# A hybrid transformer block: projections of the attention in three terms of the rounded format, residual tokens loaded into the routed rows, settling for two groups at a time

**Profile.** One profiled execution on the slowest core, in us unless ns is written; L12 is line 12 of the kernel. 1 busy time (PEld: TensorE's weight loads), 2 busy tenths in 40 slices (PEclk: granted clock), 3 DMA queues, 4 the chain that ended last, 5 costly groups with the idle time before them and its releaser, 6 DMA issues. The chain is left out here.

```text
span 3156.4 us, 54412 instructions
## 1 busy us (share of the span) xinstructions
PE 2827.4 (90%) x20256; PEld 2086.0 (66%) x20256; DVE 1754.0 (56%) x3600; ACT 1553.8 (49%) x2715; POOL 1659.9 (53%) x1998
## 2 busy tenths in 40 slices
PE   5999999999999999499997369999999689599998
PEld 2455555555555555389997358788887678489997
DVE  1557767767767767344443644656656447334443
ACT  3666666666666664145443254544445155245443
POOL 5556666666666661267775703030303047567775
PEclk9999999999999998699999589999999889699999
DMA  4741111111111101145442640514242178445442
GB/s 145 214 143 35 35 35 35 35 35 35 35 35 35 35 33 47 59 158 181 154 156 83 204 145 22 167 44 147 65 124 87 58 236 264 149 166 165 168 147 89
DMA packets 216871, 331.48 MB, mean 105 GB/s; under 512 B 37207, under 2 KB 125401, under 8 KB 215120
## 3 DMA queue, kind: packets, MB, share of 16 engines
q1 hardware_dynamic: 195920, 274.18, 28.6%
q0 software_dynamic: 16384, 45.99, 3.8%
q10 hardware_dynamic: 4352, 8.39, 0.8%
HBM read 206.70 MB, written 126.44 MB: 106 GB/s over the span
## 5 line engine op out<-in xcount | busy, mean ns | idle before, releaser
L397 POOL TENSOR_SCALAR a_e<-a_e 128x512 f32<-128x512 f32 x640 | 404.0, 631 | 114.5 <-ACT a_e L706 64.4
L706 ACT ACTIVATE a_e<-a_ps 128x512 f32<-128x512 f32 x640 | 330.2, 604 | 229.6 <-PE a_ps L498 229.0
L925 DVE TENSOR_TENSOR a_weight<-a_ps,keep 128x512 int32<-128x512 int32 x640 | 396.6, 682 | 83.0 <-PE a_ps L523 83.0
L1131 PE MATMUL e_ps<-e_w_halves,e_hT 128*128 128x256 f32 x3072 | 376.1, 284 | 0.0
L1131 PEld LDWEIGHTS e_ps<-e_w_halves,e_hT 128*128 128x128 f32 x3072 | 370.6, 192 | 0.2
L1116 PE MATMUL e_ps<-e_rowsT,e_w_halves 128*128 128x512 f32 x1536 | 360.4, 394 | 4.2 <-DVE e_rowsT L1164 4.2
L700 ACT ACTIVATE a_weight<-a_weight 128x2048 f32<-128x2048 f32 x160 | 305.4, 1909 | 106.2 <-DVE a_weight L925 106.2
L1151 ACT ACTIVATE e_ps<-e_ps,e_b 128x512 f32<-128x512 f32 x256 | 169.5, 662 | 372.9 <-PE e_ps L1116 359.7
L1116 PEld LDWEIGHTS e_ps<-e_rowsT,e_w_halves 128*128 128x128 f32 x1536 | 290.4, 191 | 64.6 <-issue 5.0
L1170 DVE TENSOR_TENSOR e_hT<-e_ps,e_hT 128x512 fp32r<-128x512 f32 x256 | 176.9, 691 | 214.8 <-ACT e_hT L1153 214.8
L1437 POOL TENSOR_TENSOR s_tbd<-s_qv,head_of 128x384 f32<-128x384 f32 (+1 forms) x48 | 47.6, 1022 | 470.7 <-ACT s_qv L1680 470.3
(11 more groups left out here) (244 smaller groups left out, 5482.3 us busy)
## 6 DMA issues: line engine op xcount, KB each, us to landing
e_w<-in_w SPq DMA_DIRECT2D x64, 1024.0 KB, 10.5
rows<-a_row SPq DMA_DIRECT2D x8, 4128.0 KB, 30.7
e_rows<-rows SPq DMA_DIRECT2D x32, 1032.0 KB, 5.1
s_hb<-hT SPq DMA_DIRECT2D x64, 512.0 KB, 4.1
yT<-s_yts SPq DMA_DIRECT2D x64, 256.0 KB, 2.4
o_yT<-yT SPq DMA_DIRECT2D x16, 1024.0 KB, 7.2
a_x<-in_x SPq DMA_DIRECT2D x16, 512.0 KB, 4.6
a_xres<-in_x SPq DMA_DIRECT2D x16, 512.0 KB, 4.3
```

Source lines behind the costliest of these rows:

```text
L397: pool.tensor_scalar(unit, unit, HIGH, LOW, ALU.min, ALU.max).then_inc(clip_step, 1)
L706: act.activation(e_ring[:, G % E_RING, r, :], ps[:, unit_no["E", n, g, r] % BANKS, :], ACT.Exp, scale=0.25).then_inc(exp_done, 1)
L925: dve.tensor_tensor(w_ring[:, G % W_RING, r, :].bitcast(I32), ps[:, unit_no["W", n, g, r] % BANKS, :].bitcast(I32), keep[:, KEEP[g % 5], : ...
L1131: last = pe.matmul(ps[:, 6 + t % 2, 0:D], hT[:, a, j, t * P:(t + 1) * P], w2_halves[:, b, j, :], start=((a, b, j) == terms[0]), stop=((a, ...
```

**Timings so far.**

| | us |
|---|---|
| time, median of 3 runs | 3153.87 (3153.81 to 3155.76) |
| time of the profiled execution | 3158.15 |
| span of the profiled execution | 3156.4 |
| PE busy in the span | 2827.4 (90%) |
| DVE busy | 1754.0 (56%) |
| POOL busy | 1659.9 (53%) |
| ACT busy | 1553.8 (49%) |

**Reference program.**

```python
x = x + attention(layernorm(x))      # 16 heads of 16
x = x + ffn(layernorm(x))            # 16 experts, top one, capacity 512
x = x + state_space(layernorm(x))    # begins with an RMS norm
x = x + ffn(layernorm(x))

def attention(x):
    q, k, v = split(x @ w_qkv.T)
    k_y = x @ w_ky.T
    L, L_y = q @ k.T / 4, q @ k_y.T / 4              # per head
    agg = sum(exp(clip(L_y, -15, 15)) * mask) + EPS
    r = log(abs(L) + EPS) - log(agg + EPS)
    w = softplus(r) * mask
    out = (w / (sum(w) + EPS)) @ v
    return out @ w_proj.T
```

**Modification.**

- Projections (`ky`, `q`, `k`, `v`): weights and turned tokens are each split into a high part, rounded to float32r, and a low part, the rest. A product is now the sum of three: high by high, high by low, low by high. The weights are split once, by ScalarE (high) and VectorE (low), out of a buffer of the exponentials' ring. The turned tokens are split in every batch: ScalarE copies the high part and VectorE subtracts it to get the low part. The reader of `xT` in the table becomes VectorE.
- Residual tokens are loaded straight into the row buffer in which the sum is made, and the wait for this buffer to be free moves from VectorE to the loading queue.
- The turned heads and the turned second tokens (`oT`, `zT`) share one buffer with the raw queries, with waits to match.
- `settle` computes its factors for two groups in one chain of GpSimd operations, with eight input buffers in place of four.

The diff, without most of its unchanged lines:

```diff
@@ -153,7 +153,7 @@
-    USES = {-8: (("xT", 0, "ACT"), ("xT", 1, "ACT")), -7: (("ky", 0, "ACT"),), -5: (("q", 0, "ACT"),),
+    USES = {-8: (("xT", 0, "DVE"), ("xT", 1, "DVE")), -7: (("ky", 0, "ACT"),), -5: (("q", 0, "ACT"),),
@@ -193,16 +193,14 @@
-        w_sb = sb("a_w", [P, DC, 3 * D])
-        wky_sb = sb("a_wky", [P, DC, D])
+        w_halves = sb("a_w_halves", [P, 2, DC * 4 * D], F32R)
...
-        x_res = sb("a_xres", [P, TILES, D])
...
-        xnT = sb("a_xnT", [P, DC, SEQ])
+        xn_halves = sb("a_xn_halves", [P, 2, DC, SEQ], F32R)
@@ -229,7 +227,6 @@
-        zT = sb("a_zT", [P, DC, SEQ])
@@ -246,10 +243,22 @@
-        oT = xnT
+        oT = zT = qraw
+        w_whole = e_ring[:, 0].rearrange("p r n -> p (r n)")
+        def w_qkv(w):
+            return w[:, 0:DC * 3 * D].rearrange("p (c n) -> p c n", c=DC)
+        def w_ky(w):
+            return w[:, DC * 3 * D:].rearrange("p (c n) -> p c n", c=DC)
+        TERMS = [(a, b, k) for a, b in ((0, 0), (0, 1), (1, 0)) for k in range(DC)]
...
+        weights_split = sem("weights_split")
+        xn_high = sem("xn_high")
@@ -344,12 +353,12 @@
-            sp.dma_start(w_sb[:, :, :], wqkv.rearrange("(c p) n -> p c n", p=P)).then_inc(weights_in, 16)
-            sp.dma_start(wky_sb[:, :, :], wky.rearrange("(c p) n -> p c n", p=P)).then_inc(weights_in, 16)
+            sp.dma_start(w_qkv(w_whole), wqkv.rearrange("(c p) n -> p c n", p=P)).then_inc(weights_in, 16)
+            sp.dma_start(w_ky(w_whole), wky.rearrange("(c p) n -> p c n", p=P)).then_inc(weights_in, 16)
...
-            sp.dma_start(x_res[:, :, :], x_t[0]).then_inc(xres_loaded, 16)
+            sp.dma_start(row[:, 0, :, D:2 * D], x_t[0]).then_inc(xres_loaded, 16)
@@ -371,9 +380,15 @@
+                    sp.dma_start(x1_t[n], row[:, n % 2, :, D:2 * D]).then_inc(x1_stored[n % 2], 16)
+                    if n == 0:
+                        sp.wait_ge(rows_filled, START + 16 * ROW_PIECES)
+                        sp.wait_ge(later_filled, START + 16 * LATER_PIECES)
+                    if 0 < n < BATCH - 1:
+                        sp.wait_ge(scattered[(n + 1) % 2], 16 * TILES * ((n + 1) // 2))
+                        sp.wait_ge(x1_stored[(n + 1) % 2], START + 16 * ((n + 1) // 2))
...
-                        sp.dma_start(x_res[:, :, :], x_t[n + 1]).then_inc(xres_loaded, 16)
-                    sp.dma_start(x1_t[n], row[:, n % 2, :, D:2 * D]).then_inc(x1_stored[n % 2], 16)
+                        sp.dma_start(row[:, (n + 1) % 2, :, D:2 * D], x_t[n + 1]).then_inc(xres_loaded, 16)
@@ -533,20 +548,23 @@
+                if n == 0:
+                    pe.wait_ge(weights_split, START + 2)
...
-                w, col = (wky_sb, 0) if kind == "ky" else (w_sb, D if kind == "k" else 0)
-                for k in range(DC):
-                    last = pe.matmul(out, w[:, k, col + half * P:col + half * P + P], xnT[:, k, :],
-                                     start=(k == 0), stop=(k == DC - 1))
+                w, col = (w_ky, 0) if kind == "ky" else (w_qkv, D if kind == "k" else 0)
+                for a, b, k in TERMS:
+                    last = pe.matmul(out, w(w_halves[:, a])[:, k, col + half * P:col + half * P + P], xn_halves[:, b, k, :],
+                                     start=((a, b, k) == TERMS[0]), stop=((a, b, k) == TERMS[-1]))
...
-                    for k in range(DC):
-                        last = pe.matmul(out[:, i * D:(i + 1) * D], xnT[:, k, t * P:(t + 1) * P],
-                                         w_sb[:, k, 2 * D:3 * D], start=(k == 0), stop=(k == DC - 1))
+                    for a, b, k in TERMS:
+                        last = pe.matmul(out[:, i * D:(i + 1) * D], xn_halves[:, b, k, t * P:(t + 1) * P],
+                                         w_qkv(w_halves[:, a])[:, k, 2 * D:3 * D],
+                                         start=((a, b, k) == TERMS[0]), stop=((a, b, k) == TERMS[-1]))
@@ -674,12 +692,15 @@
+            act.wait_ge(weights_in, START + 80)
+            act.activation(w_halves[:, 0, :], w_whole, ACT.Copy).then_inc(weights_split, 1)
+            def tokens_high(n, i):
+                filled(act, "xT", n, i)
+                act.activation(xn_halves[:, 0, i, :], ps[:, bank_of("xT", n, i), :], ACT.Copy).then_inc(xn_high, 1)
...
-                if kind == "xT":
-                    filled(act, "v", n - 1, 1)
-                    filled(act, "proj", n - 3, 1)
-                    dst = xnT[:, i, :]
-                elif kind == "ky":
+                if kind == "ky":
@@ -707,7 +728,9 @@
-                        if reader == "ACT":
+                        if kind == "xT":
+                            tokens_high(n, i)
+                        elif reader == "ACT":
@@ -820,7 +843,10 @@
-                if kind == "k":
+                if kind == "xT":
+                    dve.wait_ge(xn_high, START + DC * n + i + 1)
+                    dve.tensor_tensor(xn_halves[:, 1, i, :], src, xn_halves[:, 0, i, :], ALU.subtract).then_inc(dve_read, 1)
+                elif kind == "k":
@@ -857,8 +883,8 @@
-                    if n + 2 < BATCH:
-                        filled(dve, "v", n + 2, 1)
+                    filled(dve, "logits", n - 1)
+                    dve.wait_ge(q_ready, START + DC * min(n + 3, BATCH))
@@ -871,17 +897,12 @@
-                        if n == 1:
-                            dve.wait_ge(rows_filled, START + 16 * ROW_PIECES)
-                            dve.wait_ge(later_filled, START + 16 * LATER_PIECES)
-                        if n >= 2:
-                            dve.wait_ge(scattered[n % 2], 16 * TILES * (n // 2))
-                            dve.wait_ge(x1_stored[n % 2], START + 16 * (n // 2))
...
-                    dve.tensor_tensor(row[:, n % 2, 2 * i:2 * i + 2, D:2 * D], src.rearrange("p (t d) -> p t d", t=2),
-                                      x_res[:, 2 * i:2 * i + 2, :], ALU.add).then_inc(dve_read, 1)
+                    tokens = row[:, n % 2, 2 * i:2 * i + 2, D:2 * D]
+                    dve.tensor_tensor(tokens, src.rearrange("p (t d) -> p t d", t=2), tokens, ALU.add).then_inc(dve_read, 1)
...
+                    dve.wait_ge(q_ready, START + DC * min(n + 4, BATCH))
@@ -936,6 +957,10 @@
+                        if n == 0:
+                            dve.wait_ge(weights_split, START + 1)
+                            dve.tensor_tensor(w_halves[:, 1, :], w_whole, w_halves[:, 0, :], ALU.subtract)\
+                               .then_inc(weights_split, 1)
@@ -1192,7 +1217,7 @@
-    XS, SETS = 4, 4
+    XS, SETS, PAIR = 8, 4, 2
@@ -1247,20 +1272,22 @@
-            for g in range(groups):
-                mean, var = mv[:, g % XS, :, 0], mv[:, g % XS, :, 1]
-                pool.wait_ge(mv_ready, START + g + 1)
-                link(pool.tensor_scalar(veps[:, :], var, LN_EPS, None, ALU.add))
-                link(pool.tensor_tensor(rstd[:, :], veps[:, :], c["power"][:, :], ALU.pow))
-                link(pool.tensor_tensor(square[:, :], var, rstd[:, :], ALU.mult))
-                link(pool.tensor_tensor(square[:, :], square[:, :], rstd[:, :], ALU.mult))
-                link(pool.tensor_scalar(square[:, :], square[:, :], EPS, None, ALU.add))
-                link(pool.tensor_tensor(scale[:, g % XS, :], square[:, :], c["power"][:, :], ALU.pow))
-                pool.tensor_tensor(scale[:, g % XS, :], scale[:, g % XS, :], rstd[:, :], ALU.mult)\
-                    .then_inc(scale_ready, 1)
-                link(pool.tensor_tensor(lowered[:, :], mean, rstd[:, :], ALU.mult))
-                pool.tensor_scalar(gain[:, g, :], rstd[:, :], 1.0, None, ALU.add)
-                link(pool.tensor_scalar(shift[:, g, :], lowered[:, :], -1.0, None, ALU.mult))
+            power = c["power"][:, :].unsqueeze(1).broadcast_to([P, PAIR, TILES])
+            for g in range(0, groups, PAIR):
+                of, now = slice(g % XS, g % XS + PAIR), slice(g, g + PAIR)
+                mean, var = mv[:, of, :, 0], mv[:, of, :, 1]
+                pool.wait_ge(mv_ready, START + g + PAIR)
+                link(pool.tensor_scalar(veps[:, :, :], var, LN_EPS, None, ALU.add))
+                link(pool.tensor_tensor(rstd[:, :, :], veps[:, :, :], power, ALU.pow))
+                link(pool.tensor_tensor(square[:, :, :], var, rstd[:, :, :], ALU.mult))
+                link(pool.tensor_tensor(square[:, :, :], square[:, :, :], rstd[:, :, :], ALU.mult))
+                link(pool.tensor_scalar(square[:, :, :], square[:, :, :], EPS, None, ALU.add))
+                link(pool.tensor_tensor(scale[:, of, :], square[:, :, :], power, ALU.pow))
+                pool.tensor_tensor(scale[:, of, :], scale[:, of, :], rstd[:, :, :], ALU.mult)\
+                    .then_inc(scale_ready, PAIR)
+                link(pool.tensor_tensor(lowered[:, :, :], mean, rstd[:, :, :], ALU.mult))
+                pool.tensor_scalar(gain[:, now, :], rstd[:, :, :], 1.0, None, ALU.add)
+                link(pool.tensor_scalar(shift[:, now, :], lowered[:, :, :], -1.0, None, ALU.mult))
```

(11 more changed lines are left out.)

**Effect.** New time over old: 0.9889, so faster.

The changed kernel takes 3120.6 us (3118.9 to 3121.5, 4 runs) where the kernel before takes 3154.8 us: a ratio of 0.9889, with an interval of 0.9874 to 0.9905. The profiled executions have spans of 3119.8 and 3156.4 us, 36.6 us apart.

A forecast was written before the change was run, and what follows sets the result against it. The prediction took TensorE as the limit of the attention stage and GpSimd's chain of small operations as that of settling. Sum: 3153.9 - 52 (projections) + 8 (stalls) + 4 (weight split) - 14 (settling) = 3100 us, range 3080 to 3124.

The forecast's parts named there:

- The three terms save 52 us gross: Attention projections: three one-pass terms take 182 us of TensorE, not 246; at most 64 us off, taken as 52.
- TensorE is the limit in mid stage: Attention stage: TensorE, busy 293.5 of 300 us at full clock, is the limit, so less work for it shortens the stage.
- Stalls give 8 us back: Attention batches: 32 VectorE subtractions of about 0.69 us and one more step before the first projection cost 8 us.
- its way to the slower side: Attention: VectorE limits its busy part, TensorE waits over 4 us per batch; about 3165 us; chance of slower 0.03.
- Splitting the weights costs 4 us at the start: Ahead of the first projection: splitting the weights adds 4 us.
- Residual loads and shared buffers are free: Residual loads and shared buffers wait on work that ended several steps before, so they were given nothing.
- Settling in pairs gives 14 us: Settling, 73 us: one GpSimd chain for two groups halves it; VectorE and transfers then set about 53 us; 14 us off.
- The 6 us that the prediction took back for waiting on a whole pair: Settling: the wait for a whole pair of groups takes about 6 us back from the gain.
- the prediction's step from 73 to 53: Settling: with the GpSimd chain halved, VectorE and the transfers set about 53 us in place of 73.
- 40 us net: Attention: 52 us off for the projections, less 8 for stalls and 4 for splitting the weights.

**Why the prediction was right about the side and the range, and where it missed.**

The forecast was 3100 us, from 3080 to 3124; measured were 3120.6 us. The main cause of the outcome: the three terms made TensorE's work in each of the attention's 16 batches cheaper by 2.2 us, not by the 3.25 us that the forecast's 52 us mean, and 1.2 of the 2.2 went into other groups of TensorE that now wait longer, for the most part for VectorE, so that the batch period (the time from one batch to the next) fell by only 1.00 us (75.55 to 74.55); settling gave the larger part of the gain, 20 to 21 us. That the time fell within the range was in part luck. Settling gave 7 us more than forecast; had it given its 14, the time would have been about 3128 us, outside.

- **The three terms save 52 us gross: mis-sized, 36 us.** The term set busy time of short groups (0.97 us per product before, pipeline tail and start included) against busy time per pass in the expert stages' long runs (0.235 us). Measured from the start of a group to the start of the next, the change is from 1.83 to 1.59 us on average for each of six projections and from 1.82 to 1.60 for each of two value products: 14.63 to 12.72, or 1.91 us per batch. Four small turnings (transposes by TensorE) ahead of projections gave 0.32 more. That is 2.23 us per batch, times 16 is 36. Inside a group the starts of float32 records are 0.429 us apart, four to a projection, and those of the rounded format 0.231 us, six to a projection: 1.72 and 1.39 us. The rest is the start of each group, which the shorter passes do not shorten. The Trainium skill, "FP8 and Floating Point Precision", section "TensorE Precision Notes", puts true float32 at four passes of the array. The trace agrees: at 2.4 GHz, the full granted clock, 0.429 us is about twice 512 columns, and two such records make a product.
- **TensorE is the limit in mid stage, since it is busy for 293.5 of 300 us: failed in part.** Cheaper work for TensorE did shorten the stage, but not one for one. Its busy time holds waits as well: the same 16 records of scores counted as 1.31 us before and as 1.64 after. In mid stage it was 293.54 us before and 293.56 after, and still 287.96 of 300 in a kernel cut to one term of the three, although that one has, by the distance of its passes, an estimated 7.4 us less work for TensorE in each batch of about 74. Hand-overs set the pace as well: the scores go through a ring of five banks; a bank of second scores comes free when VectorE has masked it (a bitwise and over 128x512 elements, in one half of a batch's cycle), and one of scores against `ky` when ScalarE has taken the exponentials. The Trainium skill, "Perfetto Trace Analysis", section "Identifying the Most-Contended Engine", says that matmul busy time is a poor measure of how close TensorE is to its peak, because matmuls are pipelined, and names the share of LDWEIGHTS as one of two to read instead. This case agrees that the busy time says little: it stayed where it was while the period fell; the share of the weight loads was 158.55 of 300 us, or 53%, before and 172.81, or 58%, after.
- **Stalls give 8 us back: too little, about 20.** Of 2.23 us per batch, 1.23 went back into groups that grew. With VectorE's masks cut to half their columns in both kernels, the same projections bring the period down by 1.94 us (75.25 to 73.31), and the whole change by 47.6 us and not 34. So 0.94 us per batch of the missing gain is TensorE's wait for VectorE in the stretch of the masks: four of them take 2.48 us in either kernel, and the idle time between two such fours shrank from 0.51 to 0.18 us. The prediction named this mechanism, VectorE as the limit in its busy part, as its way to the slower side, at over 4 us per batch; it came true in part. The two subtractions per batch, which it blamed beside the masks, are 0.32 of the 0.94: without them the kernel took 3117.6 us and the period was 74.23. A place that the prediction did not name took 0.39 us per batch more: the scores behind the first value product, whose banks ScalarE's exponentials free, take 1.88 us where they took 1.49, with short masks as with long ones. That it is the exponentials is read from the traces and not tested by a run.
- **Splitting the weights costs 4 us at the start: 1.7 to 2.8 us.** The first projection starts at 25.5 us after and at 22.7 before, the first scores at 33.20 and 31.48.
- **Residual loads and shared buffers are free: right.** With them and the new settling, but float32 projections, the kernel took 3137.6 us with a period of 75.55; with settling alone 3135.8 us with 75.54.
- **Settling in pairs gives 14 us: mis-sized, 20 to 21.** The mechanism was right, a chain on GpSimd that set the pace. The timeline of GpSimd before has a chain for each group:

```profile
1774.78 1.04 POOL L1258 TENSOR_TENSOR n_scale<-n_square,power 128x4 f32<-128x4 f32 x1
...
1779.34 1.04 POOL L1258 TENSOR_TENSOR n_scale<-n_square,power 128x4 f32<-128x4 f32 x1
...
1783.91 1.04 POOL L1258 TENSOR_TENSOR n_scale<-n_square,power 128x4 f32<-128x4 f32 x1
```

  and after one for two groups:

```profile
1754.09 1.66 POOL L1281 TENSOR_TENSOR n_rstd<-n_veps,power 128x8 f32<-128x8 f32 x1
1755.82 0.20 POOL L1282 TENSOR_TENSOR n_square<-n_mv,n_rstd 128x8 f32<-128x8 f32 x1
...
1760.08 1.67 POOL L1281 TENSOR_TENSOR n_rstd<-n_veps,power 128x8 f32<-128x8 f32 x1
```

  The chain for two repeats after 5.99 us, so 3.0 us per group, where before a group took 4.57 us. VectorE waited for GpSimd's factors for 4.5 us in all, where it had waited for 25.0 before, and was busy for 40.7 of the 48 us; the DMA share was 0.73. The 6 us that the prediction took back for waiting on a whole pair were 3: from the first load to the first normalisation it now takes 12.8 us (1722.1 to 1734.9) and took 9.8 (1734.7 to 1744.5). The normalising itself, from its first to its last start, went from 69.1 to 44.1 us, more than the prediction's step from 73 to 53.

In sum, 40 us net were forecast for the attention and 12.6 arrived by the first load of settling: while the pipeline filled nothing was won (at the turning of tokens at 202 us the changed kernel is 0.2 us behind), and twelve periods later it is 12.0 us ahead. And 14 were forecast for settling and 21.2 arrived.

**What to carry to other kernels.**

Where engines hand work to one another through a few banks, measure how long each group of products takes from its start to the start of the next, not its busy time: a product made cheaper whose neighbour grows by the same amount has gained nothing. Add these lengths up over a whole period: they must give the period, and they show every place that takes something back. Before cheapening the work of the engine that looks full, look at the gaps of the engine that frees its banks; gaps of about 0.5 us behind a projection were all that this change could win under the masks, and it used up most of them. Price a short group of passes from other short groups, never from a long run.

**What the runs showed of the hardware.**

- The granted clock of TensorE was lower where its work had been made less. In the kernel cut to the first of the three terms TensorE was busy for 288 of 300 us in mid stage and not 293.6, and the clock there was 0.98 on average and no longer 1.00: in every second batch it went for a few us to the lower level, 1.2 GHz. In one such batch TensorE stood idle for 0.91 us up to 669.6 us, then was busy, and the clock fell at about 673 us; the same idle time, up to 447.4 us, stands in a batch without a fall. The stretch of that kernel:

```profile
300.00:600.00 300.00, 287.96 (x2555) 163.12 (x2553) 219.65 (x469) 192.67 (x263) 198.87 (x303) 0.98 0.11 36
```

  Its batch periods there were 73.0 to 73.1 us without such a fall, and 74.7 to 76.2 with one.

- A pass of the rounded format over 512 columns starts 0.231 us after the one before it, each with new weights; a float32 record over 512 columns starts 0.429 us after, or 0.2145 for each of its two passes. So three terms cost not three quarters of four passes but 0.81 of them, and with the start of each group 0.87 (12.72 of 14.63 us per batch).
- On GpSimd a power over 8 columns took 1.66 us and over 4 columns 1.04 us, while the multiplications of the chain took 0.20 us for either width.
